# Head fold on row halves, zero matmuls ahead of the set-up, and set-up fills moved into the first attention steps

## The diff under test

- The K fills are copied to `kT` in one piece; the fold multiplies each head alone, with the 64 rows of that head of `wqT` and `kT`, instead of a pair of heads against a block-diagonal `kbd` that had to be zeroed. Two heads' matmuls alternate between two banks. There are still 12 evacuations; on VectorE each is now two operations.
- TensorE runs 7 matmuls on a tile of zeros before it waits for the constants, and 4 after the context transposes.
- The context is multiplied by the indicators and the gate (`ctxS`) ahead of V, so ScalarE copies V out; VectorE did it with the multiplication.
- All 10 VW fills and 6 of the 8 fills of x transposes go into attention steps 0 to 3 (`LATE`), in banks 6 and 7, in steps 2 and 3 in bank 7 alone. The statistics of the second half of x go to the end of step 0 on VectorE, its normalisation to GpSimd in steps 1 and 2 (ScalarE did it).
- The attention steps are written out in full; steps 8 to 15 were a loop.

```diff
         LAG = 4
-        PEEL = 8
         def steps(eng, body):
-            for s in range(PEEL):
+            for s in range(T + LAG):
                 body(s, s % ROWS)
-            with eng.Fori(PEEL // ROWS, T // ROWS) as q:
-                for r in range(ROWS):
-                    body(ROWS * q + r, r)
-            for s in range(T, T + LAG):
...
         VWF = KC // 2
-        VW_STEPS = {0: range(0, 3), 1: range(3, VWF)}
-
-        def vw_parts(s):
-            return [(B - 1, i, i, ps[6 + i % 2]) for i in VW_STEPS.get(s, ())] if isinstance(s, int) else []
+        LATE = {0: [("vw", 0, i) for i in range(VWF)] + [("x", 2, 2)],
+                1: [("vw", 1, i) for i in range(VWF)] + [("x", 3, 3)],
+                2: [("x", g, g) for g in (4, 5)], 3: [("x", g, g) for g in (6, 7)]}
+        late = [(s, *what) for s in LATE for what in LATE[s]]
+        late_bank = [ps[6 + n % 2] if s < 2 else ps[7] for n, (s, *_) in enumerate(late)]
+        late_of = [max(m for m in range(n) if late_bank[m] is late_bank[n]) + 1
+                   if any(late_bank[m] is late_bank[n] for m in range(n)) else 0 for n in range(len(late))]
...
+        XF = 2
         fills = [("ctxT", 0, "D")]
         fills += [("k", g, "D") for g in range(NB)]
         fills += [("wqT", g, "A") for g in range(4)]
         fills += [("b1", 0, "A")]
-        fills += [("a", (b, k, g), "D") for b in range(B) for k in range(DK) for g in range(NB)]
-        fills += [("v", g, "D") for g in range(NB)]
-        fills += [("x", g, "D") for g in range(T // 2)]
-        fills += [("vw", (b, i), "D") for b in range(B - 1) for i in range(KC // 2)]
+        fills += [("a", (k, g, j), "D") for k in range(DK) for g in range(NB) for j in range(2)]
+        fills += [("v", g, "A") for g in range(NB)]
+        fills += [("x", g, "D") for g in range(XF)]
...
+        def a_parts(n, of):
+            k, g, j = fills[n][1]
+            hs = heads_of(g)
+            src = ps[n % 8][:, 0:(hs.stop - hs.start) * B * KEYS].rearrange("p (b a n) -> p b a n", b=B, n=KEYS)
+            return src, [v[:, :, k, :].rearrange("p b (a j n) -> p b a j n", j=2, n=KEYS)[:, :, hs, j, :] for v in of]
...
-            for v in vbs:
-                pool.memset(v, 0.0).then_inc(vb_zero, 1)
+            pool.memset(vb_all, 0.0).then_inc(vb_zero, 1)
...
             pool.wait_ge(ln1_nr, 1)
-            for t in range(T // 2):
-                if t == T // 4:
-                    power(2)
-                pool.tensor_scalar(xn[:, t, :], xall[:, t, :], rstd1[:, t:t + 1], nmr1[:, t:t + 1],
-                                   ALU.mult, ALU.add).then_inc(ln1_xf, 1)
+            def normalised(tiles):
+                for t in tiles:
+                    pool.tensor_scalar(xn[:, t, :], xall[:, t, :], rstd1[:, t:t + 1], nmr1[:, t:t + 1],
+                                       ALU.mult, ALU.add).then_inc(ln1_xf, 1)
+            normalised(range(T // 2))
...
+                if s == 0:
+                    power(2)
+                if s in (1, 2):
+                    pool.wait_ge(ln1_nr, 2)
+                    normalised(range((s + 1) * T // 4, (s + 2) * T // 4))
...
                 elif kind == "a":
-                    b, k, g = arg
-                    h0, nh = BANKS[g]
                     act.wait_ge(filled, n + 1)
-                    act.activation(ah[:, b, k, h0 * KEYS:(h0 + nh) * KEYS], bank[:, 0:nh * KEYS],
-                                   ACT.Copy, scale=SC_A / HD ** 0.5).then_inc(hi_done, 1)
+                    full, (hi,) = a_parts(n, (ah,))
+                    act.activation(hi, full, ACT.Copy, scale=SC_A / HD ** 0.5).then_inc(hi_done, 1)
+                elif kind == "v":
+                    a0, a1 = arg * PPB, min((arg + 1) * PPB, PAIRS)
+                    act.wait_ge(filled, n + 1)
+                    if arg == 0:
+                        act.wait_ge(vb_zero, 1)
+                    for j in range(2):
+                        rows = slice(j * HD, (j + 1) * HD)
+                        ins = act.activation(
+                            vb[rows, a0:a1, :, OFF + j * KEYS:OFF + (j + 1) * KEYS],
+                            bank[rows, 0:(a1 - a0) * B * KEYS].rearrange("p (a b k) -> p a b k", b=B, k=KEYS),
+                            ACT.Copy)
+                    ins.then_inc(act_out, 1)
                 elif kind == "x":
                     act.wait_ge(filled, n + 1)
                     act.activation(xth[:, :, 2 * arg * P:(2 * arg + 2) * P],
                                    bank[:, :].rearrange("p (k m) -> p k m", k=DK), ACT.Copy).then_inc(hi_done, 1)
-                elif kind == "vw":
-                    b, i = arg
-                    act.wait_ge(filled, n + 1)
-                    act.activation(vwh[:, b, 2 * i:2 * i + 2, :].rearrange("p c d -> p (c d)"), bank[:, :],
-                                   ACT.Copy).then_inc(hi_done, 1)
-                if n == LN1_AT:
-                    act.wait_ge(ln1_nr, 2)
-                    for t in range(T // 2, T):
-                        act.activation(xn[:, t, :], xall[:, t, :], ACT.Identity, bias=nmr1[:, t:t + 1],
-                                       scale=rstd1[:, t:t + 1]).then_inc(ln1_xn, 1)
...
-                        for b, i, n, bank in vw_parts(s)[g:(g + 1 if g < NB - 1 else VWF)]:
-                            act.wait_ge(vw_full, n + 1)
-                            act.activation(vw_at(i, b)[0], bank[:, :], ACT.Copy).then_inc(vw_hi, 1)
+                        for n in late_parts(s)[g:(g + 1 if g < NB - 1 else None)]:
+                            act.wait_ge(late_full, n + 1)
+                            src, (hi, _) = late_at(n)
+                            act.activation(hi, src, ACT.Copy).then_inc(late_hi, 1)
...
         def _(pe):
+            pe.wait_ge(warmed, 1)
+
+            def keep_warm(count, bank):
+                for _ in range(count):
+                    pe.matmul(bank[:, :], warm[:, 0:P], warm[:, :], start=True, stop=True)
+
+            def turned_x(g, bank):
+                pe.wait_ge(ln1_xf, 2 * g + 2)
+                for k in range(DK):
+                    for i in range(2):
+                        ins = pe.transpose(bank[:, (k * 2 + i) * P:(k * 2 + i + 1) * P],
+                                           xn[:, 2 * g + i, k * P:(k + 1) * P], ident[:, :])
+                return ins
+
+            def late_fill(n):
+                _, kind, b, i = late[n]
+                bank = late_bank[n]
+                wait(pe, late_lo, late_of[n])
+                if n == 0:
+                    all_emptied(pe, "v")
+                    pe.wait_ge(ld_wo, 16)
+                if kind == "x":
+                    ins = turned_x(i, bank)
+                else:
+                    for j in range(2):
+                        chunk = spans[2 * i + j]
+                        for m, (pair, o) in enumerate(chunk):
+                            ins = pe.matmul(bank[:, j * D:(j + 1) * D], vb[:, pair, b, OFF + o:OFF + o + P],
+                                            wo_s[:, pair, :], start=(m == 0), stop=(m == len(chunk) - 1))
+                ins.then_inc(late_full, 1)
+            keep_warm(7, ps[7])
...
+                    ins.then_inc(filled, 1)
+                    keep_warm(4, ps[7])
+                    continue
...
-                    w = wk_s if kind == "k" else wv_s
+                    w, moved = (wk_s, ctxT) if kind == "k" else (wv_s, ctxS)
+                    if kind == "v" and arg == 0:
+                        pe.wait_ge(ctx_sc, 1)
                     pairs = range(arg * PPB, min((arg + 1) * PPB, PAIRS))
...
-                                            w[:, k, a * P:(a + 1) * P], ctxT[:, k, :],
+                                            w[:, k, a * P:(a + 1) * P], moved[:, k, :],
                                             start=(k == 0), stop=(k == DK - 1))
...
                 elif kind == "a":
-                    b, k, g = arg
+                    k, g, j = arg
                     if n == of_kind["a"][0]:
                         all_emptied(pe, "wqT")
                         all_emptied(pe, "k")
-                    for i, a in enumerate(range(g * PPB, min((g + 1) * PPB, PAIRS))):
-                        ins = pe.matmul(bank[:, i * 2 * KEYS:(i + 1) * 2 * KEYS], wqT[:, a, k * P:(k + 1) * P],
-                                        kbd[:, a, b, :, :].rearrange("p j k -> p (j k)"), start=True, stop=True)
+                    if j == 0:
+                        continue
+                    if n >= 9:
+                        emptied(pe, n - 9)
+                    hs = heads_of(g)
+                    for a in range(hs.start, hs.stop):
+                        for h in range(2):
+                            rows = slice(h * HD, (h + 1) * HD)
+                            ins = pe.matmul(a_parts(n - 1 + h, ())[0][:, :, a - hs.start, :],
+                                            wqT[rows, a, k * P:(k + 1) * P], kT[rows, a, :, :], start=True, stop=True)
```

(154 more changed lines are left out.)

10 lines of the change are left out of this document (2 added, 8 removed).

## What the kernel has to compute

```python
def _L0_xattn_ref(queries, keys, values, indicators, Wq, Wk, Wv, Wo):
    Q = (queries @ Wq).reshape(b, nq, H, HD).transpose(0, 2, 1, 3)
    K = (keys @ Wk).reshape(b, s, H, HD).transpose(0, 2, 1, 3)
    V = (values @ Wv).reshape(b, s, H, HD).transpose(0, 2, 1, 3)
    scores = jnp.einsum('bhqd,bhkd->bhqk', Q, K) / jnp.sqrt(jnp.float32(HD))
    probs = jax.nn.softmax(scores, axis=-1)
    probs = probs * indicators[:, None, None, :]
    ctx = jnp.einsum('bhqk,bhkd->bhqd', probs, V)
    return ctx.transpose(0, 2, 1, 3).reshape(b, nq, H * HD) @ Wo
...
x = x + tanh(g_xattn) * _L0_xattn_ref(layernorm(x), ctx, ctx, indicators, Wq, Wk, Wv, Wo)
x = x + tanh(g_ffn) * _L0_ffn_ref(layernorm(x), wr, br, w1, b1, w2, b2)   # the expert with the largest score
```

## The kernel as it stood

| what | value |
|---|---|
| median of three runs | 372.06 us (370.84 to 373.69) |
| the three runs | 373.69, 370.84, 372.06 us |
| span of the profiled execution | 371.2 us (the page gives no other time of its own for it) |
| busy: TensorE / VectorE / ScalarE / GpSimd | 317.5 / 269.7 / 218.1 / 154.4 us |
| mean granted clock of TensorE | 0.967 of full |
| chain that ended last | TensorE 61%, ScalarE 13%, VectorE 12%, DMA 4% |

### Its profile

How to read it: one execution, slowest core, us unless ns; L and a number is a source line. 1 busy time by engine, 2 the same in 40 slices (tenths; PEclk the granted TensorE clock), 3 DMA queues, 4 the chain that set the end, 5 groups by cost and what they waited for, 6 DMA issues and landing times.

```text
span 371.2 us, 9904 instructions
## 1 busy us (share of the span) xinstructions
PE 317.5 (86%) x2824; PEld 249.3 (67%) x2825; DVE 269.7 (73%) x723; ACT 218.1 (59%) x847; POOL 154.4 (42%) x136
## 2 busy tenths in 40 slices
PE   4999997988889998998783079999999989999980
PEld 4897765666667876776672066776767767768750
DVE  2799656789898888888866938999975564656642
ACT  1358569995958886877732347776744444344320
POOL 8061022334434443553522404264645463646552
PEclk9999999999999999999997569999999999999997
DMA  6940420340404110000117485767622222221110
GB/s 204 363 144 1 141 87 2 128 129 29 143 29 144 41 34 29 28 28 28 43 45 252 151 280 172 246 212 260 201 72 58 65 57 63 59 66 36 47 38 1
DMA packets 27821, 38.56 MB, mean 104 GB/s; under 512 B 3145, under 2 KB 23717, under 8 KB 27653
## 3 DMA queue, kind: packets, MB, share of 16 engines
q1 hardware_dynamic: 22245, 30.94, 25.7%
q0 software_dynamic: 2016, 4.63, 3.6%
q10 hardware_dynamic: 3520, 2.49, 2.3%
HBM read 32.62 MB, written 6.34 MB: 105 GB/s over the span
## 4 chain that ended last, share of the span: by engine, by line
PE 61%; ACT 13%; DVE 12%; issue 5%; DMA 4%; POOL 2%; SPq 0%; ACTq 0%; DVEq 0%; POOLq 0%
PE ps L907 18%; PE ps L919 15%; ACT WALL L645 8%; PE ps L843 8%; PE ps L809 6%; PE ps L822 3%; DVE ptl L1108 2%; PE ps L762 2%; PE ps L779 2%; PE ps L742 2%; DMA stage<-in_L_ffn_w_dram 2%; ACT WALL L395 2%; DMA WALL<-in_L_xattn_Wk_dram 1%; PE ps L882 1%; POOL WALL L564 1%
## 5 line engine op out<-in xcount | busy, mean ns | idle before, releaser
L907 PE MATMUL ps<-fxh,WALL 128*128 128x128 f16 x736 | 95.0, 223 | 2.9 <-issue 1.5
L645 ACT ACTIVATE WALL<-ps,nb 128x77 f32<-128x77 f32 x256 | 79.1, 368 | 27.7 <-DVE nb L1035 23.5
L709 ACT ACTIVATE hid<-ps,b1c 128x128 f32<-128x128 f32 x184 | 52.6, 371 | 58.0 <-PE ps L907 57.5
L907 PEld LDWEIGHTS ps<-fxh,WALL 128*128 x736 | 66.1, 99 | 26.8 <-issue 6.8
L582 POOL TENSOR_TENSOR hl<-hid,hh 128x1024 f16<-128x1024 f32 x23 | 50.3, 2187 | 77.1 <-DVE hh L1193 77.1
L907 PE MATMUL ps<-fxl,WALL 128*128 128x128 f16 x368 | 73.8, 222 | 0.0
L919 PE MATMUL ps<-WALL,hh 128*128 x184 | 69.4, 381 | 1.8 <-DVE yo L1179 1.8
L564 POOL TENSOR_TENSOR WALL<-WALL,rz 128x1232 f32<-128x1232 f32 x16 | 36.1, 2255 | 66.5 <-DVE rz L1094 66.5
L645 ACT ACTIVATION_READ_ACCUMULATOR WALL<-ps,nb 128x1 f32 x256 | 62.7, 250 | 0.0
L919 PE MATMUL ps<-WALL,hl 128*128 x184 | 49.8, 273 | 0.0
L809 PE MATMUL ps<-WALL,xth 128*128 128x462 f16 (+1 forms) x192 | 48.5, 336 | 0.4 <-ACT WALL L645 0.4
(11 more groups left out here) (145 smaller groups left out, 586.7 us busy)
## 6 DMA issues: line engine op xcount, KB each, us to landing
stage<-in_L_ffn_w_dram SPq DMA_DIRECT2D x16, 1024.0 KB, 5.4
ra<-rowbuf SPq DMA_DIRECT2D x23, 130.0 KB
rb<-rowbuf SPq DMA_DIRECT2D x23, 130.0 KB, 2.2
WALL<-in_x_dram SPq DMA_DIRECT2D x4, 512.0 KB, 10.8
xr<-in_x_dram ACTq DMA_DIRECT2D x16, 128.0 KB, 2.1
WALL<-in_L_xattn_Wq_dram SPq DMA_DIRECT2D x1, 1024.0 KB, 9.7
WALL<-in_L_xattn_Wv_dram SPq DMA_DIRECT2D x1, 1024.0 KB, 10.9
WALL<-in_L_xattn_Wo_dram SPq DMA_DIRECT2D x1, 1024.0 KB, 12.2
```

The lines of the kernel that those rows point to most:

```text
L645: ins = act.activation(probs[:, par, h * KEYS:(h + 1) * KEYS], S[g][:, (h - h0) * KEYS:(h - h0 + 1) * KEYS], ACT.Exp, bias=nb[:, h:h + 1], ...
L709: ins = act.activation(hid[:, par, cc, :], ps[2 + 2 * par + g][:, c * P:(c + 1) * P], ACT.Gelu, bias=b1c[:, bass.ds(e * FC + cc, 1)], scal ...
L907: ins = pe.matmul(dst, part_of(e_in, q * WE + k * F + c * P, P), r[:, par, k, :], start=(k == 0 and i == 0), stop=(k == DK - 1 and i == 2))
```

## A guess before measuring

TensorE was taken to bound the set-up, and a chain changing engine steps 0 to 3. Step 0 starting 10 to 11 us earlier, less 8 to 9 us given back, nets 2 us: 370.0 us, range 362 to 377.

## On the chip

Slower: a run takes 3.8% more time than it did.

The changed kernel takes 385.71 us (median of 4 runs, 385.33 to 385.92); the kernel before, run beside it, 372.19 us. The ratio is 1.0385 with a 95% interval of 1.0353 to 1.0417: 13.5 us slower.

The account below looks back on a forecast made before the run.

Parts of the forecast that it names:

- step 0 would start 10 to 11 us earlier, near 30.5 us: Set-up: VW fills (7.61 us), six x groups and part of K removed, less a VectorE loss; 10 to 11 us gained.
- 2 to 3 us for VectorE: Fold in the set-up: twelve evacuations and the LN statistics between them hold VectorE as long; a loss of 2 to 3 us.
- six of the eight x fills, counted at 3.7 us: Set-up: taking out six of eight x groups frees about 3.7 us, as all eight took 5.0 us.
- K would gain 2 us: Set-up: the slow K fill, 7.36 us against V's 4.37 for 32 instructions, gains 2 of those 3.0 us.
- steps 0 to 3 would give back 8 to 9 us: Attention steps 0 to 3: sixteen late fills instead of five, with their waits, give back 8 to 9 us.
- step 4 onwards would go on as before: From step 4's router until the end of attention, TensorE and the other engines are bound as before.
- The way to slower that the prediction named: Steps 0 to 3: late fills waiting on each other give back all 10.5 us and 3 to 5 more: 376 us.
- The rival: Steps 0 and 1: six VW fills in front of the next scores cost the time; the experiments' theory, no chance given.

## Looking back

### Why the prediction was wrong

A fill is a group of TensorE's products or transposes that is written into one PSUM bank and then evacuated: ScalarE copies out its high half, VectorE its low half (K and V go out whole). The fold is the product of Wq and K for each head, and a step is the attention of one tile of 128 rows of x.

The main cause of the 13.5 us is the four fills of x transposes in attention steps 2 and 3. With them left out and nothing else moved (the last eight steps then read the first eight tiles of x again) the kernel took 376.54 us, 9.2 less than the changed kernel's 385.71. Both fills of a step use one PSUM bank, so the second waits on TensorE until VectorE has taken the first one's low half, late in its own list. The VW product and the next step's scores stand in order behind it on TensorE, and on ScalarE the last group of exponentials behind its evacuation. TensorE waited 7.4 us there in the two steps. With only the second fill put behind the VW product (and its high half behind the exponentials), step 2 fell from 13.4 to 8.5 us and the kernel to 381.01 us, so its place is worth 4.7 of the 9.2 us. The other 4.5 us, the fills' own work and the waits that stay in step 3, were not taken apart.

Point by point:

- **That step 0 would start 10 to 11 us earlier, near 30.5 us, was too much.** It started at 34.6, 6.6 us earlier. The prediction charged 2 to 3 us for VectorE, whose LayerNorm statistics now stand between the fold's evacuations. The fold itself lost less than that: TensorE waited 4.25 us in it, but the half rows were faster, and V began 0.4 us later than before, though the fold had begun 1.0 us earlier. Two other terms were off. The V fill, taken to be as before, ran at a granted clock of 0.50 after that wait and took 6.61 us and not 4.37. And taking out six of the eight x fills, counted at 3.7 us, freed 1.8: from the end of V to the VW fill behind them it was 4.9 us with eight of them; from the end of V to the first scores it is 3.1 us with two, of which 2.2 are a wait for their evacuation.
- **That K would gain 2 us** was 0.7 us high: it ended at 12.2 us and not 13.4, as its second half of weights came only at 9.3 us. Only 1.0 us of it reached the start of the fold, as Wq came at 12.2 us.
- **That steps 0 to 3 would give back 8 to 9 us is the step that failed.** They gave back 20.7 us (step 4's scores started 14.1 us later instead of 6.6 earlier): 11.7 in steps 0 and 1, 9.0 in steps 2 and 3. The fills moved were counted rightly; the room for them and the order in which they stand were not. For steps 0 and 1 the prediction looked at ScalarE, which had room. TensorE had none, with 14.89 of 15.6 us busy, and its busy time rose by 9.2 us: that alone is more than was counted for all four steps. For steps 2 and 3 it said that ScalarE is full, so that each high half adds itself and its wait, and it gave that wait no size of its own. ScalarE had been busy for 18.72 of 18.9 us there; after, no engine was busy for more than 21.45 of 27.9. What was full became a round of waits through TensorE, VectorE and ScalarE, 7.4 us of them on TensorE.
- **That step 4 onwards would go on as before** held in the main: 14.1 us behind at step 4, 10.9 at step 15, 12.7 in the span. No run put the loop of steps 8 to 15 back, so what writing them out costs was not tested by itself.
- **The way to slower that the prediction named, late fills waiting for each other on one or two banks with ScalarE and VectorE in order behind them, is what happened** in steps 2 and 3; its time, 376 us, was 10 us short.

The rival, that the VW fills in front of the scores in steps 0 and 1 are the loss, holds for a small part at most: with those of batch 0 back in the set-up and the x fills left in the steps, the kernel took 382.40 us, 3.3 less. With the x fills back in the set-up the place of these VW fills made no difference that stands clear (377.37 us with them in the steps, 379.55 without). With the x fills in the steps the move does not pay for itself in the traces: step 0 starts 6.1 us earlier (34.6 against 40.7), and steps 0 and 1 give 8.9 back (27.3 us against 18.4).

The rest of the change, which the prediction had about even (2 us gained in K, 2 to 3 lost on VectorE), also lost time: with the x fills and the VW fills of batch 0 both back in the set-up, the kernel took 379.55 us, 6.9 above the kernel before run beside it. Step 0 then started 7.9 us later than before: 2.7 by the later end of V, 3.7 by x fills that wait for the normalisation on GpSimd, and 1.5 by a slower VW fill. The 3.7 us belong to that arrangement alone, since the changed kernel normalises these tiles during the steps.

What stays open: the share of the lower clock by itself. By the traces it is 2.2 us in V and 2.5 us in the two VW products of steps 2 and 3 (4.80 and 4.23 against 3.27), but no run changed the clock and left the waits. The remaining 4.4 us of the loss, with the four fills left out, was not taken apart further; by the trace of the changed kernel it is the set-up's short gain (6.6 us) against what steps 0 and 1 gave back (11.7).

### What to carry to other kernels

Work moved off a busy stretch has to be placed, not only counted: look at the room of every engine that gets a share of it, and on each in-order engine ask what stands behind the moved instruction, and what it waits for. Two fills in one bank are a round trip through both evacuating engines; put the second one behind work that does not need it (here 4.7 us). Another bank might do as well; that was not tried. And a wait of TensorE can cost more than its length, since the next work may run at the lower clock (here 1.0 to 2.2 us more each time).

### What the runs showed of the hardware

- **Half rows run side by side.** Fold matmuls on rows 0 to 63 and 64 to 127 in turn, into two banks, took 0.075 us an instruction (56 in 4.21 us); the full 128 rows took 0.135 us (64 in 8.61 us), both at full clock. The Trainium skill, "TensorE: Matmul & The Clock Gate", section "The mechanism" of part 3, says that tiles in different row groups overlap; the trace agrees, with 1.8 times the rate. No run issued the halves one after the other in one bank, so how much the turns and how much the half rows give was not separated. Little came of it here: the V fill behind the fold began at 24.91 us, against 24.53 before, since TensorE had to wait 4.25 us for VectorE in the fold.
- **TensorE's clock can fall after a wait.** The granted clock was 0.50 in the V fill after 4.25 us of waiting, 0.50 in the VW product of step 2 after 3.15 us, and 0.66 over step 0's scores after 2.2 us of waiting where the statistics stood ahead of the fold. It did not fall each time: in the changed kernel itself the scores of step 0 ran at 1.00 after a wait of 2.23 us.
- **Zero matmuls ahead, and a faster K.** With them K ran at 0.15 us an instruction from its first one, where it had taken 0.23 (32 in 7.36 us). The granted clock reads 1.00 over K in both kernels, so the traces do not show why, and no run took the zero matmuls away again.
- **VectorE stands still beside GpSimd.** The expert's low half, which reads two operands from SBUF, took 4.02 us when GpSimd's product (2.25 us, from SBUF) had begun 0.4 us earlier, and 2.28 us alone. The Trainium skill, "SBUF — State Buffer", section "SBUF: two separate sides", calls the port pair that the two engines share an exclusive lock; the trace agrees: the half ended 2.15 us after the product (76.48 against 74.33). GpSimd then stood still in turn: its normalisation of four tiles, begun at 74.31 us beside the half, took 4.21 us, where it took 2.16 us in the changed kernel.
